# Last pass of a residual convolution block: the stores of fourteen image pairs issued from GpSimd's DMA queue instead of SyncE's

## The diff under test

In the last pass the stores of pairs 2 to 15 are issued by GpSimd, on its own DMA queue, each after a wait for the pair's (or half's) last VectorE instruction. SyncE keeps all loads, both reloads and the stores of pairs 0 and 1; where a store stood ahead of a load that needed the same event, SyncE now waits for that event itself (`wait_out(6)`, `wait_out(7)`). Sizes and counts of the transfers stay as they were.

```diff
@@ -428,65 +428,44 @@
                     sp.dma_start(pair_view(out, PAIR3[0])[:, cols], out_of(0)[:, cols]).then_inc(stored[0], 16)
                     sp.dma_start(x3[3][:, cols], pair_view(x, PAIR3[3])[:, cols]).then_inc(x3_loaded[3], 16)
 
-            def store_half(u, k):
-                cols = half_of(u, k)
-                sp.wait_ge(two_out, first_two(u) + k + 1)
-                sp.dma_start(pair_view(out, PAIR3[u])[:, cols], out_of(u)[:, cols]).then_inc(stored[u], 16)
-
-            def store_whole(u):
-                wait_out(u)
-                sp.dma_start(pair_view(out, PAIR3[u]), out_of(u)).then_inc(stored[u], 16)
-
             def reload_sums(n):
                 u = NP - 2 + n
                 wait_stored(RELOADED[u])
                 sp.wait_ge(y2_spilled[n], 16)
                 sp.dma_start(slot3(u)[:, 0:PIX], y2_spill[n]).then_inc(y2_loaded[n], 16)
 
-            def store_ring(u):
-                n = NQ // STORES[u]
+            def store_psum_pair():
+                n = NQ // STORES[IN_PSUM]
                 for first in range(0, NQ, n):
-                    sp.wait_ge(ring_out, nth(u, first + n - 1))
-                    if u == IN_PSUM or u in AGAIN:
-                        view = lambda ap: rounds_of(ap, first, first + n)
-                    else:
-                        view = lambda ap: ap[:, 2 * first * CH:2 * (first + n) * CH]
-                    sp.dma_start(view(pair_view(out, PAIR3[u])), view(out_of(u))).then_inc(stored[u], 16)
+                    sp.wait_ge(ring_out, nth(IN_PSUM, first + n - 1))
+                    sp.dma_start(rounds_of(pair_view(out, PAIR3[IN_PSUM]), first, first + n),
+                                 rounds_of(out_of(IN_PSUM), first, first + n)).then_inc(stored[IN_PSUM], 16)
 
             store_first()
-            store_ring(1)
+            store_psum_pair()
             wait_stored(0)
             load(4)
-            store_ring(2)
-            store_ring(3)
             wait_out(3)
             load(5)
             wait_stored(2)
             load(6)
-            store_half(4, 0)
             wait_stored(3)
             load(8)
-            store_half(4, 1)
             wait_out(4)
             load(9)
-            store_half(5, 0)
-            store_half(5, 1)
             wait_out(5)
             load(10)
             reload_sums(0)
-            store_whole(6)
+            wait_out(6)
             load(11)
             reload_sums(1)
-            store_whole(7)
+            wait_out(7)
             load(12)
             load(13)
-            store_ring(8)
             wait_out(8)
             load(15)
             wait_stored(7)
             load(14)
-            for u in range(9, NP):
-                store_ring(u)
             for u in range(NP):
                 wait_stored(u)
 
@@ -566,6 +545,35 @@
                 half = slice(C * h, C * h + C)
                 nc.gpsimd.tensor_scalar(part_diag[half, half], bn_avg[half, half], 2.0 * NP * NQ / GN_SCALE, None,
                                         ALU.mult).then_inc(part_diag_ready, 1)
+
+            def store_half(u, k):
+                cols = half_of(u, k)
+                pool.wait_ge(two_out, first_two(u) + k + 1)
+                nc.gpsimd.dma_start(pair_view(out, PAIR3[u])[:, cols], out_of(u)[:, cols]).then_inc(stored[u], 16)
+
+            def store_whole(u):
+                if u in TWO_PASS:
+                    pool.wait_ge(two_out, first_two(u) + 2)
+                else:
+                    pool.wait_ge(ring_out, nth(u, NQ - 1))
+                nc.gpsimd.dma_start(pair_view(out, PAIR3[u]), out_of(u)).then_inc(stored[u], 16)
+
+            def store_ring(u):
+                n = NQ // STORES[u]
+                for first in range(0, NQ, n):
+                    pool.wait_ge(ring_out, nth(u, first + n - 1))
+                    cols = slice(2 * first * CH, 2 * (first + n) * CH)
+                    nc.gpsimd.dma_start(pair_view(out, PAIR3[u])[:, cols], out_of(u)[:, cols]).then_inc(stored[u], 16)
+
+            store_ring(2)
+            store_ring(3)
+            for u in (4, 5):
+                store_half(u, 0)
+                store_half(u, 1)
+            store_whole(6)
+            store_whole(7)
+            for u in range(8, NP):
+                store_ring(u)
 
         @block.scalar
         def _(sc):
```

## The program it belongs to

```python
def reference(x, w1, b1, gamma1, beta1, w2, b2, gamma2, beta2):
    v = group_norm(x, G=32)                    # no affine, 2 channels a group
    y = conv3x3(v, quantize(w1, 8 bits)) + b1
    y = relu(batchnorm(y, gamma1, beta1))      # statistics over N, H, W
    y = conv3x3(y, quantize(w2, 8 bits)) + b2
    y = batchnorm(y, gamma2, beta2)
    return x + relu(y + v)
```

## Where the time went without the edit

| what | value |
|---|---|
| time, median of 3 runs (lowest to highest) | 534.28 us (533.75 to 534.83) |
| the profiled execution: its time, its span | 531.67 us, 529.9 us |
| busy over the span: PE, DVE, ACT, POOL | 92%, 82%, 67%, 18% |
| DMA queue q1 (SyncE's): moved, share of 16 engines | 94.40 MB, 47.1% |
| HBM read, written | 59.88 MB, 33.89 MB |

### One profiled run, no edit

The page is one execution under the profiler, slowest core; times in us unless marked ns, Lnnn a source line. Parts: engine busy times, 40 slices in busy tenths (PEclk is TensorE's granted clock), DMA queues, the critical chain, the costliest instruction groups (busy, mean ns, idle before and its releaser), DMA issues.

```text
span 529.9 us, 22460 instructions
## 1 busy us (share of the span) xinstructions
PE 486.1 (92%) x10393; PEld 411.5 (78%) x10393; DVE 433.7 (82%) x628; ACT 354.9 (67%) x393; POOL 93.0 (18%) x155
## 2 busy tenths in 40 slices
PE   3999999999999999999999999999996869996980
PEld 1899999999999787899888888988885447653440
DVE  7999989999999856997988897787877978984560
ACT  3899799999899954766555555666513779473450
POOL 2027356666551500010000000000001000000000
PEclk9999999999999999999999999999999999998895
DMA  8834775433333000014343300000075999999998
GB/s 285 346 130 130 257 260 186 183 130 132 130 134 130 10 7 7 4 49 169 136 153 128 126 4 2 4 4 2 4 248 203 356 395 405 392 398 407 431 428 351
DMA packets 23093, 96.12 MB, mean 181 GB/s; under 512 B 8152, under 2 KB 9560, under 8 KB 18264
## 3 DMA queue, kind: packets, MB, share of 16 engines
q1 hardware_dynamic: 22816, 94.40, 47.1%
q10 hardware_dynamic: 184, 0.30, 0.2%
HBM read 59.88 MB, written 33.89 MB: 177 GB/s over the span
## 4 chain that ended last, share of the span: by engine, by line
PE 80%; DMA 8%; DVE 6%; ACT 2%; issue 1%; SPq 0%; DVEq 0%; ACTq 0%
PE conv_ps L1314 71%; DMA xa<-in_x_dram 4%; DMA out_dram<-xa 3%; PE conv_ps L1410 3%; PE conv_ps L1433 2%; PE conv_ps L1456 2%; DVE slots L1204 1%; DVE slots L1198 1%; DMA slots<-in_x_dram 1%; DVE split L1226 1%; ACT split L782 1%; ACT split L787 1%; DVE slots L1220 1%; DVE xa L1220 1%; PE conv_ps L1277 1%
## 5 line engine op out<-in xcount | busy, mean ns | idle before, releaser
L1314 PE MATMUL conv_ps<-split,wmat 64*64 64x385 f16 (+3 forms) x9216 | 380.2, 324 | 1.4 <-ACT split L602 1.4
L1314 PEld LDWEIGHTS conv_ps<-split,wmat 64*64 64x64 bf16 x9216 | 342.3, 107 | 35.4 <-DVE wmat L891 1.4
L636 ACT ACTIVATE slots<-conv_ps,par,evac_scale 128x784 f32<-128x784 f32 x124 | 123.9, 1000 | 93.8 <-PE conv_ps L1314 92.1
L1009 DVE BATCH_NORM_STATS2 bn_tup<-slots 128x6 f32<-128x392 f32 x166 | 81.9, 555 | 14.6 <-ACT slots L636 14.6
L1410 PE MATMUL conv_ps<-slots,bn_tup 128*128 128x392 f32 x160 | 56.0, 511 | 9.0 <-ACT conv_ps L769 8.9
L908 DVE BATCH_NORM_STATS2 small<-slots 128x6 f32<-128x448 f32 x112 | 61.8, 614 | 1.2 <-DMA slots<-in_x_dram 1.2
L976 DVE TENSOR_TENSOR split<-slots,split 128x3136 f16<-128x3136 f32 (+4 forms) x36 | 57.2, 1607 | 3.5 <-ACT slots L616 0.8
L1410 PEld LDWEIGHTS conv_ps<-slots,bn_tup 128*128 128x128 f32 x160 | 31.2, 197 | 33.6 <-issue 13.1
L978 DVE SCALAR_TENSOR_TENSOR split<-slots,split 128x3248 f16<-128x3248 f32 (+3 forms) x18 | 53.6, 2979 | 2.3
L962 DVE TENSOR_SCALAR slots<-slots,bn_w 128x3248 f32<-128x3248 f32 (+3 forms) x18 | 30.4, 1689 | 20.9 <-ACT split L594 20.4
L594 ACT ACTIVATE split<-slots,bn_w 128x3248 f16<-128x3248 f32 x14 | 43.2, 3083 | 0.0
(11 more groups left out here) (148 smaller groups left out, 364.4 us busy)
## 6 DMA issues: line engine op xcount, KB each, us to landing
slots<-in_x_dram SPq DMA_DIRECT2D x51, 392.0 KB, 5.8
slots<-in_x_dram SPq DMA_DIRECT2D x11, 1568.0 KB, 10.1
out_dram<-slots SPq DMA_DIRECT2D x9, 1568.0 KB, 19.8
split<-in_x_dram SPq DMA_DIRECT2D x4, 1568.0 KB, 16.0
y_spill<-slots SPq DMA_DIRECT2D x3, 1624.0 KB, 7.6
slots<-y_spill SPq DMA_DIRECT2D x3, 1624.0 KB, 6.8
out_dram<-slots SPq DMA_DIRECT2D x6, 784.0 KB, 7.9
y_spill<-slots SPq DMA_DIRECT2D x2, 1568.0 KB, 5.6
```

The lines of the kernel that those rows point to most:

```text
L636: nc.scalar.activation(dst, src, ACT.Identity, bias=bias, scale=scale, accum_out=total).then_inc(evacuated[ph], 1)
L1009: ins = nc.vector.bn_stats(bn_tup[:, 2 * (n - first) + s, :], rows[s])
L1314: return nc.tensor.matmul(bank[:, r0:r1, w0:w1], lhs, rows[:, top + r0:top + r1, w0 + kx - 1:w1 + kx - 1], start=n == 0 and part is hi_all ...
```

## On the chip

The kernel now needs 0.95% more time.

With the change the kernel takes 538.69 us (median of 4 runs, 538.13 to 541.19); the kernel before, timed beside it, takes 534.56 us (4 runs). The ratio is 1.0095, with a 95% interval of 1.0066 to 1.0124: slower by about 1%. The profiled execution took 538.9 us with a span of 536.9 us, 7.0 us above the span before. The profiled execution of before (531.67 us) lies 2.9 us under its median and that of after lies at it, so the 7.0 us can be taken apart by the two traces, but the price of the change is the 4 to 5 us of the timed runs: 4.1 us by the medians, 5.1 us by the ratio.

What follows compares the result with a forecast made beforehand. Taken as bound by the DMA engines in the last pass: 514 + 13.0 + 3.7 = 530.7 us, about 1 us later, plus perhaps 1 us landing, about +2 us; forecast 536.3 us, range 530 to 543 us.

Steps and rivals of the forecast that it cites:

- the late stores take about half of the rate: In the last pass, stores of pairs 8 to 11 run beside the last loads, each queue getting about half the rate.
- The assumption that waits ahead of SyncE's issues cost nothing: In the last pass, SyncE's waits cost nothing because transfers stand in a backlog; the change removes no idle DMA time.
- two terms too small: After pair 14's load: 13.0 us of compute, then 3.7 us for a store plus perhaps 1 us for its landing.
- one too large: About three stores' time, 11 us, moves ahead of pair 14's load in the last pass.
- The load's landing: Pair 14's load in the last pass lands near 514 us instead of 503.3 us.
- The compute behind the load: Compute after pair 14's load lands can't shrink and takes 13.0 us, as before.
- The last store: At the end of the span, 3.7 us, plus perhaps 1 us because less backlog hides its landing.
- The rival of the prediction: Last pass: mixed loads and stores hold 430 GB/s; 40 us at 383 become 36 or less, giving 530.5 us; faster 0.32.

## Looking back

### Why the kernel became slower, and which step of the prediction was off

**The main cause, by how it was predicted.** The forecast was slower by about 2 us, for one reason: with two queues on the same 16 engines the late stores take about half of the rate, so that pair 14's load, the last one, lands near 514 us instead of 503.3, and the compute and the last store behind it have nothing left to hide them. That is what happened. The load lands at 514.2 us; GpSimd's queue had 46.6% of the DMA engines from 466 to 515 us. From the issue of pair 7's store, into whose buffer this load goes, to the load's landing it took 45.8 us where it had taken 36.8. With the stores of pairs 9 to 15 held back until that load had landed, and still on GpSimd's queue, it landed at 503.3 us, 37.1 us after the issue of pair 7's store, and the kernel took 536.35 us, at a ratio of 1.0033 to the kernel before instead of 1.0095. With only the stores of pairs 2 to 7 on GpSimd's queue the ratio was 0.9984, no loss.

**GpSimd's queue as such is not the cause.** With the late stores on ScalarE's queue instead, the load took 25.05 us as against 25.17 and the kernel took 540.12 us. Either queue took its turn beside SyncE's: from 472 to 489 us SyncE's queue had 50.9% and GpSimd's 48.0% of the DMA engines in the changed kernel, and in the kernel with the late stores on ScalarE's queue, where three queues had work then, each had 32.3 to 34.5%. The Trainium skill states in "DMA: Bandwidth & Descriptors", section "Queues, rings and completion order", that each DMA engine goes round the queues for which it has work, a packet at a time. The near-equal shares of these traces agree with that rule. What is GpSimd's own is small and at the very end: its last store took 6.7 us from the result to the end of the span, ScalarE's 5.6 us, in one trace each.

**The assumption that waits ahead of SyncE's issues cost nothing held.** Before the change the DMA engines were busy in spite of them (share 0.99 to 1.03 from 420 to 520 us; at the start of the last pass they were not, with 0.54 from 405 to 410 us), and the kernel in which only the stores of pairs 2 to 7 left SyncE's queue, and with them some of its waits, gained nothing that can be measured (ratio 0.9984, interval 0.9957 to 1.0011). The order that the single queue imposed, with the last loads ahead of the stores of pairs 9 to 15, was in effect a priority for the loads. It left the five stores of pairs 9 to 13, by estimate 5 x 3.7 = 18.5 us of moving (1568 KB each at the 430 GB/s of the trace), as a reserve for the 12.9 us in which pairs 14 and 15 are computed (503.3 to 516.3 us). With two queues that reserve is spent early: all stores that were ready had gone when the compute was still running (from 522 to 524 us the DMA share is 0.15, from 524 to 526 us 0.00).

**Where the sum was off: two terms too small, and one too large that luck made up for.** The prediction took 514 + 13.0 + 3.7 us plus perhaps 1 us for the last landing, in the profiled span's terms 531.7 us; the span came out at 536.9 us.

The load's landing, said to be near 514 us, was 514.2, but partly by luck. The late stores were said to put it off by 11 us, about three stores' time; from the issue of pair 7's store to the landing they cost 45.8 - 36.8 = 9.0 us. The other 2.0 us are a later issue of pair 7's store in this execution (468.5 instead of 466.5 us). Half of it is there before the last pass begins. Its cause isn't shown; the late stores, which come after it, aren't it, and in the five kernels with the stores of pairs 2 to 7 on GpSimd's queue, which have the same program up to there, it was issued between 465.5 and 468.5 us.

The compute behind the load, said to be 13.0 us, took 16.0 (514.2 to 530.2 us), since TensorE had idled for 9.3 us and came back at a granted clock of 0.50, the 1.2 GHz level. With 120 small matmuls put into that wait the last 32 matmuls took 10.77 us instead of 13.81, as in the kernel before. The Trainium skill describes this fall in "TensorE: Matmul & The Clock Gate", Part 1: a TensorE without work goes to half its clock. The trace agrees, with 0.50 at the end of the wait and 1.00 ahead of it.

The last store, said to be 3.7 us plus about 1, took 6.7 us from the last VectorE result to the end of the span. Its stretches in the changed kernel, microsecond by microsecond:

```profile
530.00:531.00 1.00, 0.00 (x0) 0.00 (x0) 0.20 (x1) 0.00 (x0) 0.50 (x1) 1.00 0.01 0
531.00:532.00 1.00, 0.00 (x0) 0.00 (x0) 0.00 (x0) 0.00 (x0) 0.03 (x1) 0.88 0.47 201
...
535.00:536.00 1.00, 0.00 (x0) 0.00 (x0) 0.00 (x0) 0.00 (x0) 0.00 (x0) 0.50 0.07 25
536.00:537.00 1.00, 0.00 (x0) 0.00 (x0) 0.00 (x0) 0.00 (x0) 0.00 (x0) 0.50 0.00 0
```

About 1.3 us pass from the result at 530.2 us to the first bytes, 3.6 us in moving, and 1.8 us from the last bytes to the end. Together the two terms make 3.0 + 2.0 = 5.0 us, nearly all of the 5.2 us that the span came out above the sum. The timed runs show 4 to 5 us of loss where the prediction had 2. The traces differ by 7.0 us, and by 5.0 us without the 2.0 us of the later issue, which fits the timed runs; the parts are those of one trace each.

**The rival of the prediction fell.** It held that loads and stores side by side would raise the rate of mixed stretches from 383 GB/s to 430. From 470 to 480 us the changed kernel moved 389 GB/s with a share of 1.01, and from 420 to 520 us as a whole 402 GB/s, where the kernel before moved 408.

**Settled and not.** That the late stores beside the last load are the cause is settled, by two kernels that keep them behind it in different ways. The time that the lower clock costs is shown in the trace (3.0 us), not firmly in the timed runs. The 1.8 us that stay with the stores held back stand beside 3.0 us in which nothing moved, between the load's last bytes and the first held store; that the one is the cause of the other was not tried separately.

### What to carry to other kernels

Where the DMA engines are already busy all the time, as here, a second queue need not add rate (402 GB/s against 408); it changes who goes first. If one queue's order puts the last loads ahead of stores that are ready, those stores are the work that hides the last computation, and a second queue spends them too early: keep loads first (one queue, or a wait that holds the stores), and ask of each such change what will still be moving when the last pair is computed. When a load that the last computation needs comes later, add to its delay the slower clock of an engine that had to wait (3.0 us here), and the full start and end of a transfer that now stands alone (here 1.3 us ahead of its bytes and 1.8 us behind them).

### What the runs showed of the hardware that was not expected

A last store of 1568 KB that nothing overlaps took 6.7 us from the result to the end of the span on GpSimd's queue, and 5.6 us on ScalarE's (533.0 to 538.6 us), of which the moving itself is 3.6 to 3.8 us. Pair 7's store, issued into the backlog of its moment, took 18.1 us with one queue at work, 20.6 us with two and 26.5 us with three; while three queues had work, each had about a third of the DMA engines (33.6%, 34.5% and 32.3% from 472 to 489 us).
